# Row sums of two expert passes read the weighted products from PSUM instead of SBUF

**Profiler page.** One profiled execution on the slowest core, in us unless ns is written; L12 is line 12 of the kernel. 1 busy time (PEld: TensorE's weight loads), 2 busy tenths in 40 slices (PEclk: granted clock), 3 DMA queues, 4 the chain that ended last, 5 costly groups with the idle time before them and its releaser, 6 DMA issues.

```text
span 888.4 us, 21064 instructions
## 1 busy us (share of the span) xinstructions
PE 756.4 (85%) x5479; PEld 659.0 (74%) x5480; DVE 684.9 (77%) x2219; ACT 593.1 (67%) x1658; POOL 602.5 (68%) x776
## 2 busy tenths in 40 slices
PE   5998899999999999999988777787777899777750
PEld 4866688888888888888875777786665898667750
DVE  4989999999999999999994767777662575554540
ACT  4877789989989989889872545555452565454440
POOL 4578766666666666666662777777774677777775
PEclk9999999999999999999997999999998999999995
DMA  7426456676676776676513898999996999999941
GB/s 241 151 71 166 148 184 207 219 238 203 222 237 200 227 234 202 223 236 199 197 50 99 283 307 297 310 300 310 303 303 203 350 363 343 302 305 293 305 154 77
DMA packets 137626, 205.77 MB, mean 232 GB/s; under 512 B 38962, under 2 KB 74290, under 8 KB 137546
## 3 DMA queue, kind: packets, MB, share of 16 engines
q1 hardware_dynamic: 113101, 130.72, 47.7%
q0 software_dynamic: 24448, 74.14, 22.3%
HBM read 87.99 MB, written 116.81 MB: 231 GB/s over the span
## 4 chain that ended last, share of the span: by engine, by line
DVE 37%; issue 24%; POOL 11%; PE 11%; DMA 10%; SPq 4%; ACT 1%; POOLq 0%; DVEq 0%; ACTq 0%
POOL out_rows L609 8%; DVE st L993 6%; DVE x L1103 6%; DVE scaled L1090 5%; DVE att L1070 4%; DMA row_in<-bins 4%; DMA bins<-row_in,put_at 4%; DVE kv L1076 4%; POOL bins L609 3%; DVE top_i L1023 3%; DMA out_rows<-xh,put_at 2%; DVE scores_top L1011 2%; SPq L459 2%; PE ps_q L679 1%; DVE scores_top L1006 1%
## 5 line engine op out<-in xcount | busy, mean ns | idle before, releaser
L609 POOL DMA_INDIRECT out_rows<-xh,put_at x143 | 145.2, 1015 | 57.6 <-issue 39.9
L609 POOL DMA_INDIRECT bins<-row_in,put_at x143 | 143.8, 1006 | 57.7 <-issue 37.9
L594 POOL DMA_INDIRECT bins<-rows x128 | 127.1, 993 | 72.0 <-POOL rows L587 47.5
L679 PE MATMUL ps_q<-h_t,wq 128*128 128x256 f32 x512 | 133.3, 383 | 0.0
L543 POOL TENSOR_TENSOR c_rest<-c_sb,c_head 128x240 fp32r<-128x240 f32 x64 | 44.8, 700 | 87.2 <-DVE x L1103 84.1
L679 PEld LDWEIGHTS ps_q<-h_t,wq 128*128 128x128 f32 x512 | 92.8, 191 | 13.6 <-ACT h_t L899 0.4
L798 PE MATMUL ps_q<-we_head,row_head 128*128 x288 | 87.3, 303 | 8.6 <-DVE row_rest L1234 8.6
L1261 DVE SCALAR_TENSOR_TENSOR row_in<-row_in 128x256 f32<-128x256 f32 x144 | 63.3, 480 | 28.8 <-ACT row_in L955 28.2
L858 ACT ACTIVATE q_t<-ps_q,bq_sb 128x256 f32<-128x256 f32 x128 | 60.4, 472 | 36.5 <-PE ps_q L679 36.5
L558 POOL TENSOR_TENSOR x_beta<-xh,beta_sb 128x512 f32<-128x512 f32 x64 | 81.9, 1280 | 0.8 <-DVE x L1103 0.8
L701 PEld LDWEIGHTS ps_mg<-wg_centred,h_t 128*128 128x128 f32 x512 | 64.4, 196 | 22.7 <-issue 20.7
(11 more groups left out here) (169 smaller groups left out, 2401.3 us busy)
## 6 DMA issues: line engine op xcount, KB each, us to landing
bins<-zeros SPq DMA_DIRECT2D x48, 768.0 KB, 4.6
row_in<-bins SPq DMA_DIRECT2D x128, 260.0 KB, 4.0
row_in<-bins SPq DMA_DIRECT2D x160, 132.0 KB, 2.3
xh<-in_x SPq DMA_DIRECT2D x64, 256.0 KB, 2.8
c_sb<-in_ctx_t SPq DMA_DIRECT2D x64, 120.0 KB, 2.8
we<-in_we_t SPq DMA_DIRECT2D x8, 512.0 KB, 6.5
bins<-row_in,put_at POOLq DMA_INDIRECT x143, 3.9
out_rows<-xh,put_at POOLq DMA_INDIRECT x143, 4.5
```

Source lines behind the costliest of these rows:

```text
L594: pool.indirect_dma_start(out=bins[0], in_=r[:, t, :], out_offset=bass.IndirectOffsetOnAxis(ap=r[:, t, POS_COL:POS_COL + 1].bitcast(I32), ...
L609: pool.indirect_dma_start(out=bins[1] if k == 0 else out, in_=row_in[:, t, :] if k == 0 else y[:, t, :], out_offset=bass.IndirectOffsetOnA ...
L679: mm = pe.matmul(ps_q[dc][:, 0:S], wq[:, c, dc * P:(dc + 1) * P], h_t[:, c, :, :], start=(c == 0), stop=(c == KC - 1))
```

**Timings so far.**

| | before |
|---|---|
| median of 3 runs | 890.44 us |
| the 3 runs | 893.2, 888.53, 890.44 us |
| span of the profiled execution | 888.4 us |
| mean granted TensorE clock | 0.966 of full speed |
| dense part and table, to POOL's first put of pass 0 | 489.3 us |
| pass 0: POOL's first put to its last | 489.3 to 677.3 us |
| pass 1: POOL's first put to its last | 690.9 to 880.1 us |

**Computes.**

```python
x = x + xattn(ctx_1024, _layernorm(x), ...)
tokens = _layernorm(x)
weights = jax.nn.softmax(jnp.einsum('bsh,eh->bse', tokens, gate_w), axis=-1)
top2_w, top2_idx = jax.lax.top_k(weights, 2)
y = jax.nn.relu(jnp.einsum('nh,edh->ned', flat, expert_w) + expert_b[None, :, :])
sel = jnp.take_along_axis(y, flat_idx[:, :, None], axis=1)
x = x + jnp.sum(sel * flat_w[:, :, None], axis=1)
```

**Modification.** ACT's relu and weighting now write back into the PSUM bank that they read, `ps_y[j % YB]`, in both passes. DVE's sums take the weighted product from that bank: in pass 0 as the second tensor (`in1`) beside the loaded row, in pass 1 as the first tensor beside the partial sum. Both had two SBUF tensors before and have one PSUM and one SBUF tensor now. The outputs of the sums are where they were. ACT no longer writes `y`, so DVE does that alone, and the wait until the place in `y` has landed in DRAM moves from ACT's `weigh` to DVE's `sum_rows`. No instruction is added to an engine's work and none is taken away.

```diff
@@ block.scalar, weigh @@
                 number = pair_number(k, i, j)
                 act.wait_ge(s_py, number + 1)
-                if k == 1 and not (isinstance(number, int) and number < (TRIPS + 1) * PAIRS):
-                    act.wait_ge(s_put[j % PAIRS], put_count(k, i, j))
-                bank = j % YB
+                out_of = ps_y[j % YB]
                 j = j % PAIRS
                 for t in range(2):
-                    to = y[:, 2 * j + t, :] if k == 1 else row_in[:, 2 * j + t, 0:D]
                     w = D + (W0_COL, W1_COL)[k]
-                    a = act.activation(to, ps_y[bank][:, t, :], ACT.Relu, scale=row_in[:, 2 * j + t, w:w + 1])
+                    a = act.activation(out_of[:, t, :], out_of[:, t, :], ACT.Relu, scale=row_in[:, 2 * j + t, w:w + 1])
                 a.then_inc(s_y, 1)
@@ block.vector, sum_rows @@
                 dve.wait_ge(s_y, number + 1)
                 if k == 1:
                     dve.wait_ge(s_part[j % PAIRS], 32)
+                    if not (isinstance(number, int) and number < (TRIPS + 1) * PAIRS):
+                        dve.wait_ge(s_put[j % PAIRS], put_count(k, i, j))
+                out_of = ps_y[j % YB]
                 j = j % PAIRS
                 pair = slice(2 * j, 2 * j + 2)
                 if k == 0:
-                    for t in range(2 * j, 2 * j + 2):
+                    for n, t in enumerate(range(2 * j, 2 * j + 2)):
                         at = dve.scalar_tensor_tensor(out=row_in[:, t, 0:D], in0=row_in[:, t, D:2 * D],
                                                       scalar=row_in[:, t, D + S_COL:D + S_COL + 1],
-                                                      in1=row_in[:, t, 0:D], op0=ALU.subtract, op1=ALU.add)
+                                                      in1=out_of[:, n, :], op0=ALU.subtract, op1=ALU.add)
                 else:
                     dve.tensor_copy(put_at[:, pair], row_in[:, pair, D + ID_COL].bitcast(I32))
-                    at = dve.tensor_tensor(y[:, pair], y[:, pair], row_in[:, pair, 0:D], ALU.add)
+                    at = dve.tensor_tensor(y[:, pair], out_of[:], row_in[:, pair, 0:D], ALU.add)
                 at.then_inc(s_sum2, 1)
```

**After the run.** Change in run time: -0.93%.

| | before | changed |
|---|---|---|
| median of 6 runs | 890.79 us | 882.75 us |
| lowest and highest | 886.81 to 893.2 us | 880.44 to 884.97 us |
| span of the profiled execution | 888.4 us | 880.4 us |
| to POOL's first put of pass 0 | 489.3 us | 489.8 us |
| pass 0, first put to last | 188.0 us | 185.6 us |

The ratio is 0.9907 with a 95% interval of 0.9884 to 0.9929: 8.3 us less, 6.3 to 10.3. The forecast was 881.4 us in a range of 877.5 to 887.5, so the direction, the range and the size hold. The two profiled spans differ by 8.0 us, which the table divides within rounding: 2.4 us in pass 0, 0.5 between the passes and 5.8 in pass 1, less 0.6 us in the dense part, where the programs are the same.

A forecast was written before the change was run, and what follows sets the result against it. POOL's puts were taken to bound pass 1, and pass 0 in part, with DVE's two-SBUF-input instructions lengthening some. Gains of 6.0 + 2.2 + 0.8 = 9.0 us took 890.4 to 881.4 us, range 877.5 to 887.5.

The forecast's parts named there:

- What bounds the kernel: POOL's puts fill pass 1; early pass 0 alternates between POOL's pace and the lap of put, landing, load, transpose, products, sum.
- What lengthens a put: A DVE instruction reading two SBUF tensors some 0.13 us after a put's start; 60 puts took over 1.00 us.
- Step 1: Pass 1's sum (line 1266) gets one PSUM operand: all lengthening of its puts goes, 6.0 us less.
- Step 2: Pass 0's sums (line 1261) get PSUM as second operand: 2.2 us less in 590 to 680 us, 0.8 in 488 to 590.
- Step 3: DVE's sums in both passes cost the same from PSUM as from SBUF: taken as 0.
- Step 4: ACT writes PSUM in place of SBUF: -29 to +117 ns an instruction, taken as 0.
- Step 5: The wait for landed puts moves from ACT to DVE: costs 0, with 14 us to spare.
- Step 6: DMA rate in pass 1 rises from 277 to some 287 GB/s; bandwidth was there, counted as 0.
- rival B: Another wait takes a part: pass 0's lap eats all 3.0 us, pass 1 loses half of 6.0; 887.4 us, chance 0.12.
- The sum: Whole kernel: 6.0 + 2.2 + 0.8 = 9.0 us less, from the median 890.4 to 881.4 us.
- A: No change: puts stay at 1007 and 1018 ns in the two passes, time 890.4 us; chance 0.08.
- C: Slower: DVE becomes pass 0's bound through longer line 1261 instructions; 898.1 us, chance 0.05.

The follow-up runs named there:

- half loads: Pass 0's loads from its second trip on leave out 128 of 256 features: changed kernel so altered, ratio 0.9828, 877.72 us; kernel before so altered, ratio 0.9940, 887.24 us.
- third dose: Changed kernel plus, after each sum of pass 1, a DVE copy of 128x512 float32 from SBUF to SBUF: ratio 0.9908, median 884.28 us.

**Why the prediction was right, and where not.**

*What bounds the kernel.* Right. From the 14th put of pass 1 on, POOL leaves 0.30 us between its puts in both kernels; the puts take 0.97 us after the change, and the time followed the puts' time.

*What lengthens a put.* Right, and shown: operand alone gives the gain, all but the operand gives nothing, and an added two-SBUF instruction brings 23 long puts back. "Two SBUF inputs" was only the case at hand, though. The fast copy does it too. That both use a second SBUF stream on DVE, by inputs or by a fast mode, is my reading and is not shown; later in a put the copy is held and the add is not, so the two are not alike throughout. The condition was also half of it. The prediction had only that DVE is at it some 0.13 us after the put's start. It must have begun before the put as well: adds that began 0.026 us before it or later ran through the same moment and lengthened no put.

*Step 1, pass 1: 6.0 us.* Right: from the 14th put on it took 164.4 in place of 170.8 us, 6.4 less. To the 14th put, counted as nothing, it took 0.6 us longer. The wait ahead of the 13th had grown by 0.8 us, and between kernels it varies by more than that. The pass alone measured 6.4 us.

*Step 2, pass 0: 2.2 us late and 0.8 us early.* The sum was near: 2.1 us by the kernel with pass 0 alone, with 0.1 to 4.3 possible, for 3.0. That it came so near is in part luck, as the waits that decide it vary by 3.7 us between traces of the same lines. The division was not borne out. In the trace of the changed kernel the gain to the 77th put was 2.0 us (99.3 for 101.3) and from there on 0.4 (86.3 for 86.7). In the early half POOL's waits beyond 0.30 us only grew from 1.8 to 2.3 us; a put that leaves sooner also starts the next load sooner, which may be why, but no run separates it. In the late half the prediction had no wait. There they grew from 0.1 to 2.2 us, 1.6 of it the unexplained gap and 0.5 a wait for a sum, and in the other four traces with these lines they were 2.2 to 4.2 us. The late half of the kernel before was an unusually smooth one: with pass 1 alone changed it has 2.8 us of waits. The open form, PSUM as the second tensor, behaves like line 1234, as taken.

*Step 3, sums at 0.* Right, 477 and 683 ns. The 65 ns more by the Trainium skill's table ("VectorE: DVE Perf Modes", TRN2 errata) were not seen: 3 and 9 ns less.

*Step 4, ACT's write: -29 to +117 ns, taken as 0.* It is -28 ns, at the lower bound. "ScalarE: Activation LUTs" of the Trainium skill, section "Step-by-step: what each stage is for", says that ACT writes PSUM faster than SBUF; the trace agrees, by 28 ns at 128x256. It moved nothing that can be measured, as the kernel without the operand shows.

*Step 5, the moved wait at 0.* Right. DVE waits 50.1 us for landed puts, and POOL none the longer from the 14th put on.

*Step 6, DMA.* Right for pass 1. In pass 0 the size of the loads does count, as the half loads show by 3 us, which the prediction had under rival B. Whether bandwidth or the time of a single load does it is not shown.

*The sum.* The prediction says that the profiled execution is 2.0 us below the median, but it compares a span with a device time. The two differ by 1.8 us in the profiled execution of the changed kernel (880.4 and 882.16), so the profiled execution of the kernel before was near its median. The forecast doesn't hang on it.

*Rivals.* A (no change) fell: the puts are at 971 and 969 ns. The supposition in "SBUF — State Buffer" of the Trainium skill, section "Who interferes with whom", that a `tensor_tensor` leaves descriptor generation alone, is contradicted by 30 of the 60 long puts before (the other 30 are under a `scalar_tensor_tensor`), none in pass 1 after, and 23 with an added `tensor_tensor`. Its rule on two-port copies agrees with 12 of the 13 long puts of the third dose, but the rule has the pair held for the whole instruction, and here 25 copies that began up to 0.43 us into a put, and 10 from 0.78 us on, took 0.42 or 0.43 us as if undisturbed. B is there in pass 0 only: POOL's waits beyond 0.30 us grew from 1.9 and 3.5 us to between 4.5 and 8.2, of which 1.6 is the unexplained gap, and B had 3.0. In pass 1 the wait ahead of the 13th put varies too much to tell, and from the 14th on there is none of it. C fell with step 3.

**What to carry to other kernels.**

When POOL issues indirect DMAs back to back and sets the pace, look at the spread of their durations and not only at the mean, and lay DVE's instructions beside the long ones. A DVE instruction with two SBUF inputs, or a fast SBUF copy, that begins before such a DMA and runs across its start holds it up by what is left of the instruction, less about 0.13 us; the same sum with one operand in PSUM cost DVE nothing more here and took the delay away. Put the effort in the pass where POOL has a queue before it: there nearly all of it came through (6.6 us of shorter puts gave 5.8 in the trace and 6.4 by the medians), while in the pass that waits for its own loads 5.0 us of shorter puts gave about 2, with 0.1 to 4.3 possible. Don't read the gain of such a pass from one trace of each kernel.

**What the runs showed of the hardware.**

- An indirect DMA of 128 rows takes POOL 0.969 us if undisturbed, at 1 KB and at 2 KB a row. A DVE instruction with two SBUF inputs that began before it and still runs some 0.13 us after its start delays it to that instruction's end plus 0.84 to 0.85 us (60 of 60 long puts in the kernel before). For adds of 128x512, 0.035 us ahead was enough (110 of 110) and 0.026 us was not: none of the 51 that began from 0.026 us before to 0.116 us after the put's start delayed it, and the first 35 of them took up to 0.75 us instead.
- The conflict has a second place. A 417 ns copy that began 0.53 to 0.76 us into a put always ended 1.19 to 1.20 us after the put's start (21 of 21), and took up to 661 ns. So from somewhere before 0.53 to about 0.78 us the put holds something that the copy needs. Here too the first one wins: two copies that began 0.47 us into a put kept their usual time, and the puts took 1.00 and 1.01 us. Adds with two SBUF inputs are not held there (31 of 31 at 0.67 to 0.69 us). This is read from the ends of the instructions alone.
- DVE adds over 128x512 took 683 ns with one PSUM operand and 692 with two SBUF ones. The median of the latter is 686; the mean holds those that a put held up, to 751 ns at most.
- ACT in place in PSUM takes 444 ns for 128x256, and 472 ns from PSUM to SBUF.
- The gap of 1.9 us on POOL at one fixed put of pass 0 was in seven of the eleven kernels and is unexplained.
